# Routing each batch one iteration earlier in a fused adaLN, attention and expert kernel

### Which function is being tuned?

```python
# x: (4, 512, 128) f32; 8 experts, DFF = 256, two experts to a token
mod = (silu(c) @ wmod).reshape(4, 6, 1, 128)
sa, ca, ga, sb, cb, gb = mod[:, 0], ..., mod[:, 5]
ga = (2 * (ga >= 0) - 1) * maximum(abs(ga), 0.25)     # gb likewise
h = layernorm(x) * (1 + ca) + sa
q, k, v = h @ Wq + bq, h @ Wk + bk, h @ Wv + bv
s = where(causal, q @ k.T / sqrt(128), -1e30)
w = exp(s - max(s over both axes)); w = w / sum(w over both axes)
x = x + ga * (w @ v)
h = layernorm(x) * (1 + cb) + sb
topv, topi = top_k(h @ gate_w + gate_b, 2); probs = softmax(topv)
for e in range(8):
    z = (h @ w1[e] + b1[e]) * (h @ w2[e] + b2[e])
    y = silu(z @ wg[e] + bg[e]) @ w3[e] + b3[e]
    out += sum(probs * (topi == e)) * y
x = x + gb * out
```

### Which lines change?

The routing of a batch moves from two iterations after its attention to the next one: batches 0 and 1 are routed in iterations 1 and 2, batch 2 behind the loop, and batch 3 in the first three tiles' steps. The second normalising of batches 0 to 2 goes from ScalarE to VectorE. The first normalising of batches 2 and 3 goes from GpSimd to VectorE and ScalarE, so that GpSimd only subtracts weights and sends. The first scores are issued ahead of v's bias and no longer wait for the gates, whose PSUM bank is another; ScalarE takes the gates' magnitudes. The table of tiles is built two steps later.

```diff
-            return (7, 7, 1, 2)[b]                  # turned2_in
+            return 1 if b < B - 1 else 7
...
-        TABLE_AT = (0, 1, 2, 4)
+        TABLE_AT = (2, 3, 4, 6)
@@ GpSimd
             weights_lo(0)
-            refine1(2, B, 3)
-            normalise1(2)
-            normalise1(3)
             for b in range(2):
                 row_to(b)
             for n in range(1, 2 * NCH):
                 weights_lo(n)
             for b in range(B):
                 send(b)
@@ ScalarE, new order from batch 1 on
+            weights_hi(2)
+            qk_round(1, 0)
+            exps(0)
+            qk_round(1, 1)
+            weights_hi(3)
+            guess1(3)
+            ht_take(2)
+            weights_hi(4)
+            normalise1(3)
+            guess2(0)
+            weights_hi(5)
+            qk_rounds(2)
+            weights_hi(6)
+            exps(1)
+            h2t_take(0)
+            ht_take(3)
+            weights_hi(7)
+            route_rows(0)           # h2_take, gap_exp
+            guess2(1)
+            qk_rounds(3)
+            exps(2)
+            h2t_take(1)
+            route_rows(1)
+            exps(3)
+            guess2(2)
+            h2t_take(2)
+            route_rows(2)
+            guess2(3)
             xt_round(0)
+            normalise2(3)
             xt_round(1)
+            h2t_take(3)
+            expert.load(0)
+            xt_round(2)
+            bias_g(0)
+            expert.load(1)
+            zt_take(0)
+            route_rows(3)
+            nc.scalar.preload_act_table_set("silu_and_others")
+            xt_round(3)
+            for i in range(2, NT + 1):
@@ VectorE, the loop
+            for b in range(1, B - 1):
+                row_max(b)
+                refine2_begin(b - 1)
+                all_max(b)
+                refine2_end(b - 1)
+                less_max(b)
+                normalise2(b - 1)
+                v_take(b + 1)
+                total_inverse(b)
+                logits_begin(b - 1)
+                logits_end(b - 1)
+                attended(b)
+                probs(b - 1)
+                positions(b - 1)
+                if b == 1:
+                    layer2(b)
+            row_max(3)
+            all_max(3)
+            less_max(3)
+            layer2(2)
+            first_tiles_begin()
+            total_inverse(3)
+            refine2_begin(2)
+            refine2_end(2)
+            normalise2(2)
+            attended(3)
+            first_tiles_end()
+            layer2(3)
+            logits_begin(2)
+            logits_end(2)
+            probs(2)
+            refine2_begin(3)
+            refine2_end(3)
+            positions(2)
...
+            xt_rest(2)
+            zt_rest(0)
+            logits_begin(3)
+            first_sum(1)
+            expert.load(2)
+            first_product(1)
+            logits_end(3)
+            xt_rest(3)
+            for i in range(2, NT + 4):
...
+                    zt_rest(i - 1)
+                if i == 2:
+                    probs(3)
+                    positions(3)
@@ TensorE
             project_v(0)
+            scores(0)
+            v_bias(0)
             turn_x(1)
...
+            for b in range(1, B):
                 scores(b)               # with rank(b - 2) after its first block
                 if b + 1 < B:
                     project_qk(b + 1, 0)
                     project_qk(b + 1, 1)
                 turn_max(b)
                 if b == 1:
+                    turn_x(3)
                 spread_max(b)
                 if b + 1 < B:
                     project_v(b + 1)
+                    v_bias(b + 1)
+                    turn_x2(b - 1)
                 values(b)               # with gate(b - 1), turn_h2(b - 1) inside
+            turn_x2(2)
+            gate(2)
+            turn_h2(2)
+            rank(2)
             first_steps()
...
                 turn_rows(0)            # first_steps
                 turn_rows(1)
-                rank(B - 1)
                 up(0)
+                turn_x2(B - 1)
+                turn_rows(2)
+                expert.load(2)
+                turn_z(0)
+                gate(B - 1)
+                turn_h2(B - 1)
+                up(1)
+                turn_rows(3)
...
+            for i in range(2, NT + 3):
...
+                if i == 2:
+                    rank(B - 1)
```

More of the change, by code:

```diff
@@ L489, in weights_lo @@
                 ins.then_inc(w_lo_ready, 1)
[L492 to L523, removed]
             def row_to(b):
@@ L546, in send @@
                             rows[:, b % 2, j, k], None).then_inc(routed[b], 16)
-            weights_lo(0)
-            refine1(2, B, 3)
-            normalise1(2)
-            normalise1(3)
             for b in range(2):
                 row_to(b)
-            for n in range(1, 2 * NCH):
+            for n in range(2 * NCH):
                 weights_lo(n)
@@ L639, in guess2, with normalise1 @@
                 rsqrt_guess(1, slice(b * J, b * J + J), rs2_ready)
+            def normalise1(b):
+                act.wait_ge(norm1_ready, b + 1)
+                act.wait_ge(xt_ps_ready, b - 1)
+                for j in range(J):
+                    n = b * J + j
+                    ins = ac(xn[:, b % 2, j], x[:, b, j], ACT.Identity, bias=nmr[:, 0, n:n + 1],
+                             scale=rstd[:, 0, n:n + 1])
+                ins.then_inc(xn_ready, 1)
             def normalise2(b):
                 act.wait_ge(norm2_ready, 2 * b + 2)
-                if b >= 2:
-                    act.wait_ge(x2t_ps_ready, b - 1)
+                act.wait_ge(x2t_ps_ready, b - 1)
                 for j in range(J):
@@ L675, in gap_exp, with guess1, route_rows @@
                 ac(gap_e[:, blocks], gap[:, blocks], ACT.Exp).then_inc(gap_e_ready, 1)
[L677 to L681, removed]
+            def guess1(b):
+                act.wait_ge(var1_ready, b + 1)
+                rsqrt_guess(0, slice(b * J, b * J + J), rs1_ready)
+            def route_rows(b):
+                h2_take(b)
+                gap_exp(b)
@@ L682, in _, with qk_rounds @@
+            def qk_rounds(b):
+                for n in range(2):
+                    qk_round(b, n)
+            guess1(0)
             ht_take(0)
-            guess1(1, 2, 2)
-            qk_round(0, 0)
-            qk_round(0, 1)
+            guess1(1)
+            act.wait_ge(gates_ps, 1)
+            ac(gates[:], psum[0:B, 3, 0:2 * D].rearrange("p (n d) -> p n d", n=2), ACT.Abs, scale=2.0)                 .then_inc(gates_size, 1)
+            qk_rounds(0)
             weights_hi(0)
+            weights_hi(1)
@@ L687, in _ @@
+            guess1(2)
             ht_take(1)
[L688 to L718, removed]
@@ L745, in silu, with zt_take @@
                 ac(s, psum[:, G, 0:F], ACT.Silu).then_inc(m_s, 1)
[L747 to L750, removed]
+            def zt_take(t):
+                act.wait_ge(m_zt_ps, t + 1)
+                ac(zt_hi[:, t % 2], psum[:, ZT, 0:F], ACT.Copy).then_inc(m_zt_hi, 1)
+            expert.load(0)
[7 more added lines that the diff above has]
+            for i in range(2, NT + 1):
+                if i >= 3:
+                    act.wait_ge(m_s, i - 2)
                     bias_g(i - 2)
@@ L754, in _ @@
                 expert.load(i)
-                if has(i - 1):
-                    act.wait_ge(m_zt_ps, i)
-                    ac(zt_hi[:, (i - 1) % 2], psum[:, ZT, 0:F], ACT.Copy).then_inc(m_zt_hi, 1)
+                zt_take(i - 1)
                 if has(i + 2):
@@ L810, in refine1, with normalise, normalise1, normalise2 @@
                                               op0=ALU.add, op1=ALU.mult))
-                done(vec.scalar_tensor_tensor(out=nmr[:, 0, rows], in0=mv[:, 0, rows, 0], scalar=-1.0,
-                                              in1=rstd[:, 0, rows], op0=ALU.mult, op1=ALU.mult))
+                vec.scalar_tensor_tensor(out=nmr[:, 0, rows], in0=mv[:, 0, rows, 0], scalar=-1.0,
+                                         in1=rstd[:, 0, rows], op0=ALU.mult, op1=ALU.mult).then_inc(norm1_ready, 1)
+            def normalise(layer, b, ready):
+                if b >= 2:
+                    dve.wait_ge((xt_ps_ready, x2t_ps_ready)[layer], b - 1)
+                for j in range(J):
+                    n = b * J + j
+                    ins = vec.tensor_scalar(norms[:, layer, b % 2, j], x[:, b, j], rstd[:, layer, n:n + 1],
+                                            nmr[:, layer, n:n + 1], ALU.mult, ALU.add)
+                ins.then_inc(ready, 1)
+            def normalise1(b):
+                dve.wait_ge(norm1_ready, b + 1)
+                normalise(0, b, xn_ready)
+            def normalise2(b):
+                dve.wait_ge(norm2_ready, 2 * b + 2)
+                normalise(1, b, xn2_ready)
             def refine2_begin(b):
@@ L953, in _, with layer1, layer2, row_max @@
             vec.tensor_copy(c_t[:], psum[:, 7, 0:B]).then_inc(c_t_ready, 1)
-            dve.wait_ge(x_loaded[0], 16)
```

(188 more changed lines are left out.)

72 lines of the change are left out of this document (26 added, 46 removed).

### What does the profiler show before the change?

How to read it: one execution, slowest core, us unless ns; L and a number is a source line. 1 busy time by engine, 2 the same in 40 slices (tenths; PEclk the granted TensorE clock), 3 DMA queues, 4 the chain that set the end, 5 groups by cost and what they waited for, 6 DMA issues and landing times.

```text
span 187.6 us, 4486 instructions
## 1 busy us (share of the span) xinstructions
PE 157.8 (84%) x1027; PEld 130.1 (69%) x1027; DVE 133.9 (71%) x470; ACT 120.0 (64%) x308; POOL 111.3 (59%) x161
## 2 busy tenths in 40 slices
PE   3989999997778366899999999999999999999300
PEld 1535666766567253688799999999999999998100
DVE  1878555578785846788767778888887887774584
ACT  6165849885281616167778878888888888887300
POOL 7167999992777787776435554555444444444800
PEclk9999999999988555579999999999999999999955
DMA  4995956995111125433231221112211651040065
GB/s 144 222 309 171 271 167 197 337 386 186 46 57 59 43 71 115 103 114 101 56 88 56 56 45 54 54 57 59 56 50 46 172 176 30 28 142 16 7 176 159
DMA packets 30383, 21.96 MB, mean 117 GB/s; under 512 B 3194, under 2 KB 29189, under 8 KB 30358
## 3 DMA queue, kind: packets, MB, share of 16 engines
q1 hardware_dynamic: 26502, 16.65, 31.1%
q0 software_dynamic: 2272, 4.24, 6.9%
q10 hardware_dynamic: 1584, 0.79, 1.4%
HBM read 15.78 MB, written 6.34 MB: 118 GB/s over the span
## 4 chain that ended last, share of the span: by engine, by line
PE 61%; DVE 10%; SPq 9%; DMA 8%; issue 6%; ACT 3%; POOL 2%; POOLq 0%; DVEq 0%
PE psum L1350 8%; PE psum L1192 5%; PE psum L1220 5%; PE psum L1381 4%; PE psum L1383 4%; PE psum L1382 4%; PE psum L1127 4%; PE psum L1128 4%; PE psum L1129 4%; PE psum L1371 4%; PE psum L1362 4%; PE psum L1161 3%; SPq L417 2%; SPq L421 2%; DMA wmod<-in_L_wmod_dram 2%
## 5 line engine op out<-in xcount | busy, mean ns | idle before, releaser
L561 POOL DMA_INDIRECT y_rows<-y,xg x39 | 45.3, 1162 | 46.1 <-ACT y L733 45.1
L544 POOL DMA_INDIRECT xs_rows<-rows,pos_i x32 | 31.1, 972 | 12.8 <-issue 9.2
L944 DVE TENSOR_TENSOR h2t<-psum,rec 128x512 f32<-128x512 f32 x39 | 27.0, 692 | 15.0 <-PE psum L1129 14.9
L1381 PE MATMUL psum<-rec,zt_hi 128*128 x78 | 25.8, 331 | 0.1
L1350 PE MATMUL psum<-rec,st 128*128 x156 | 23.7, 275 | 0.6 <-ACT st L741 0.6
L487 POOL TENSOR_TENSOR rec<-raw,rec 128x256 fp32r<-128x256 f32 x32 | 22.2, 734 | 1.0 <-ACT rec L635 1.0
L1383 PE MATMUL psum<-rec,zt_hi 128*128 x78 | 22.2, 284 | 0.0
L1382 PE MATMUL psum<-rec,zt_lo 128*128 x78 | 22.2, 284 | 0.0
L745 ACT ACTIVATE ht<-psum 128x256 f32<-128x256 f32 x39 | 15.0, 384 | 10.0 <-PE psum L1383 9.6
L1350 PEld LDWEIGHTS psum<-rec,st 128*128 128x128 f32 x156 | 20.6, 191 | 0.8 <-issue 0.8
L1127 PE MATMUL psum<-rec,xt 128*128 x39 | 19.8, 507 | 1.4 <-DVE h2t L944 1.4
(11 more groups left out here) (191 smaller groups left out, 362.1 us busy)
## 6 DMA issues: line engine op xcount, KB each, us to landing
xg<-xs_rows SPq DMA_DIRECT2D x39, 65.0 KB, 1.9
raw<-in_L_ffn_w_dram SPq DMA_DIRECT2D x8, 256.0 KB, 4.4
raw<-in_L_ffn_wg_dram SPq DMA_DIRECT2D x4, 512.0 KB
rec<-in_L_ffn_b_dram SPq DMA_DIRECT2D x2, 1024.0 KB, 6.9
raw<-y_rows SPq DMA_DIRECT2D x3, 512.0 KB, 4.3
x<-in_L_attn_x_dram SPq DMA_DIRECT2D x4, 256.0 KB, 4.3
rec<-in_L_ffn_w_dram SPq DMA_DIRECT2D x2, 512.0 KB, 6.5
rec<-in_L_ffn_bg_dram SPq DMA_DIRECT2D x1, 1024.0 KB, 10.1
```

The costliest lines, as they stand in the source:

```text
L544: nc.gpsimd.indirect_dma_start(xs_rows, bass.IndirectOffsetOnAxis(pos_i[:, n:n + 1].bitcast(U32), axis=0), rows[:, b % 2, j, k], None).the ...
L561: nc.gpsimd.indirect_dma_start(y_rows, bass.IndirectOffsetOnAxis(xg[:, t % XR, AT_TO:AT_TO + 1].bitcast(U32), axis=0), y[:, t % YR], None, ...
L944: vec.tensor_tensor(x12[:], psum[:, UP], b12, ALU.add).then_inc(m_x12, 1)
L1381: mm(acc, hi, w_hi, start=False, stop=False, skip_group_check=True)
```

### How fast was the old version?

| what | us |
|---|---|
| median of 3 runs | 189.47 (188.57 to 189.61) |
| the profiled execution's own time | 189.34 |
| its span in the trace | 187.6 |
| TensorE busy | 157.8 |
| VectorE busy | 133.9 |
| ScalarE busy | 120.0 |
| GpSimd busy | 111.3 |

### Did it help?

Change in run time: +5.5%.

The changed kernel took 199.86 us (median of 4 runs, 198.61 to 201.01) against 189.54 us before: a ratio of 1.055, 95% interval 1.045 to 1.064. The profiled execution took 198.61 us, its span is 196.9 us against 187.6.

What follows compares the result with a forecast made beforehand. The prediction took the relay from attention into the expert tiles as the bound, with tile 9's arrival moving the end nearly one for one: 72 + 12.8 + 2.8 = 87.6 us, 5.0 us earlier, so 184.5 us, range 180.8 to 188.8.

Steps and rivals of the forecast that it cites:

- Sends one iteration earlier bring the first tile 7 us earlier: Relay into the expert tiles: positions of batches 0 and 1 about 9 us earlier, first tile about 7 us earlier, near 63 us.
- The turns and gates that move into other iterations were given no price: Attention iterations: TensorE carries the moved turns and gates; the forecast states no time for them.
- VectorE's second normalising costs little, because TensorE carries the moved turns and gates meanwhile: Attention iterations: second normalising of batches 0 to 2 on VectorE costs little beside TensorE's moved work; no size given.
- First scores ahead of v give about 1 us: Attention: issuing scores ahead of v gives perhaps 1 us of the first tile's gain of about 7 us.
- Row numbers of batch 3 at 72 us: Routing after tile 1's product: positions of batch 3 complete at an estimated 72 us, against 73.8 us before.
- One way to end slower: Woven stage stretches, batch 3's positions come at 76 us, new wait lowers the clock: about 192 us; chance of slower 0.13.
- Tile 9 comes 15.6 us after them, behind a wait of some 3 us: Sends and landing 12.8 us, reloading 2.8 us: tile 9 at 87.6 us, 5.0 us earlier; TensorE waits some 3 us.

### Why was the prediction wrong?

The main cause of the measured loss of 10 us is the earlier routing itself, from which the prediction expected its gain. With the change's other two parts alone (first scores ahead of v, GpSimd without normalising) the kernel took 191.9 us; with the earlier routing added to them, and the last routing still ahead of the tiles, it took 200.8 us. So about 8 us come with the earlier routing and 2.4 with the other two parts. Part of that hangs on GpSimd's subtraction of the weights, which slows VectorE: with the subtraction cut to one column of 256 in both, the two kernels took 189.5 and 195.0 us.

*Sends one iteration earlier bring the first tile 7 us earlier.* This step failed first. It took the landing of GpSimd's row transfers for what held the first tile (tile 0), and so expected that tile near 63 us. TensorE's timeline of the kernel before says otherwise:

```profile
50.15 1.06 PE L1243 MATMUL psum<-gate_w,h2t 128*128 128x8 f32 x8 [0.87 <-ACT h2t L655]
...
53.78 0.38 PE L1205 MATMUL psum<-rowsum,ones 128*128 128x1 f32 x2 [1.11 <-ACT ex L629]
...
69.04 0.42 PE L1289 MATMUL psum<-before,ones_bf 128*128 128x256 bf16 x1
70.35 0.45 PE L1276 MATMUL psum<-ident,xg 128*128 128x128 f32 x1 [0.89 <-DMA xg<-xs_rows]
```

TensorE waited 0.89 us for the first tile; the routing of the last batch, its waits included, and the clearing of a PSUM bank stood in front of it until 69.46 us. No earlier send could have given more than that 0.89 us as long as that routing stood in front. The change does let tile 0 pass batch 3's routing, but the attention ended 4.7 us later and batch 2's routing still stood between, so that tile 0 came at 70.05 us instead of 70.35. The sends didn't gain what was expected either: row numbers of batches 0 and 1 were to come some 9 us earlier, and came 3.3 and 1.9 us earlier (42.45 us instead of 45.78, 54.15 instead of 56.00), because the iteration after which batch 0's now come ended 6.3 us later than before.

*The turns and gates that move into other iterations were given no price.* Wrong: of the 4.7 us by which the attention ended later, 2.5 us lie in its iterations 1 to 3. (The other 2.2 lie before the first addition and are gone with GpSimd's subtraction cut to one column of 256: 24.1 us.) Up to the additions of the four attention results, and from the last to the row numbers of batch 3, the kernels took, in us:

| kernel | to the first addition | iteration 1 | iteration 2 | iteration 3 | from there to row numbers of batch 3 |
|---|---|---|---|---|---|
| before | 24.89 | 9.63 | 11.84 | 12.53 | 14.92 |
| the other two parts alone | 27.26 | 9.45 | 10.75 | 13.21 | 15.00 |
| the same, subtraction cut | 24.28 | 10.69 | 10.65 | 13.26 | 14.92 |
| and earlier routing, last routing in front, subtraction cut | 25.32 | 12.41 | 11.66 | 11.09 | 17.38 |
| the same, subtraction whole | 28.19 | 15.45 | 11.70 | 12.04 | 17.39 |
| the change | 27.10 | 13.73 | 11.63 | 11.12 | 20.91 |

(In the third line, iteration 1 holds a wait of ScalarE of 2.35 us for a weight's DMA; in the fourth, one of 0.97 us reaches into it.) Iteration 1 had no time to give: TensorE waited 0.37 us in it before. Turning, gating and turning back a batch is work that iterations 2 and 3 did before, partly in the shadow of the waits for maximum and exponentials. Put into iteration 1 it lengthens that iteration, and iteration 3 keeps waits with nothing to fill them. In TensorE's timeline of the changed kernel:

```profile
34.67 0.66 PE L1271 MATMUL psum<-ident,norms 128*128 128x128 f32 x4 [1.26 <-DVE norms L806]
...
56.40 0.27 PE L1236 MATMUL psum<-ident,mx 128*1 128x128 f32 x1 [1.58 <-DVE mx L968]
57.04 0.38 PE L1240 MATMUL psum<-gmx,ones 1*128 1x1 f32 x2 [0.37 <-DVE gmx L972]
59.12 0.47 PE L1244 MATMUL psum<-rowsum,ones 128*128 128x1 f32 x2 [1.70 <-ACT ex L592]
...
68.83 0.19 PE L1301 MATMUL psum<-member,before 128*128 128x40 bf16 x1 [2.51 <-DVE member L875]
...
98.79 0.33 PE L1314 MATMUL psum<-ident,xg 128*128 128x128 f32 x1 [2.92 <-DMA xg<-xs_rows]
```

The three waits from 56.40 to 59.12 us make 3.65 us in iteration 3; before, the waits there (gate, maximum, exponentials) made 0.87 + 0.37 + 1.11 = 2.35 us, with more work in the iteration. And the tail didn't shrink: batches 2 and 3 are still routed behind the attention, batch 2's turning now behind the values instead of inside them, and batch 3's refining behind all but the last step of batch 2's routing. With the last routing in front, that tail took 17.4 us against 14.9. TensorE's turning of batch 3 in that kernel (subtraction cut) and before:

```profile
68.67 1.12 PE L1273 MATMUL psum<-ident,norms 128*128 128x128 f32 x4 [2.60 <-ACT norms L619]
```

```profile
64.44 1.11 PE L1234 MATMUL psum<-ident,norms 128*128 128x128 f32 x4 [0.74 <-ACT norms L648]
```

It starts 8.2 us after the attention's end instead of 5.6. The table also parts the two costs. With the last routing in front, the earlier routing lengthens the tail by 2.4 or 2.5 us whether GpSimd subtracts or not. The three iterations together it lengthens by 5.8 us with the subtraction whole (39.2 against 33.4 us), but only by 0.6 us with the subtraction cut (35.2 against 34.6), or up to 2.0 us if the longer wait for a weight in the latter is taken off. So the work moved between iterations is dear where VectorE is slowed and the clock falls, and cheaper by far without. About 1 us of each difference lies before the first addition, where no routing stands, and isn't the routing's.

*VectorE's second normalising costs little, because TensorE carries the moved turns and gates meanwhile.* Wrong as well. In the change, batch 0's takes 2.50 us beside GpSimd's subtraction, and TensorE waits 1.26 us for it; batch 2's, with no subtraction beside it, takes 1.23 us. With the subtraction cut and the last routing in front, batch 0's takes 1.11 us too:

```profile
30.58 1.11 DVE L807 TENSOR_SCALAR norms<-x,rstd,nmr 128x128 f32<-128x128 f32 x4
```

Short refining operations of batch 2's first normalising, which the change also gave to VectorE, take 0.65 us beside the subtraction instead of 0.16. With the first normalising of batches 2 and 3 put back on GpSimd, which then subtracted late and without a gap, one 128x128 operation of the second normalising took 10.07 us and the kernel 206.3 us.

*First scores ahead of v give about 1 us.* Right where nothing slows VectorE: with the subtraction cut, the kernel with the other two parts alone has the first addition 0.8 us earlier than the kernel before with the same cut (24.28 against 25.05). In the change VectorE's slowed refining of batch 2 stands between the maximum over rows and the maximum over all, and the addition comes 2.2 us later instead.

*Row numbers of batch 3 at 72 us.* They came at 84.5 us. The attention's 4.7 us are one part; the other is that in the woven stage, where the last routing alternates with the first tiles, they wait for tile 1, whose first product came 5.9 us after tile 0's, against 2.8 before. One way to end slower had been named: this stage stretches, row numbers come at 76 us, the new wait lowers the clock again, 192 us in all. That happened, and it is the smaller part, 3.5 of the 9.3 us by which the traced run grew: from the attention's end to tile 9 the change took 1.5 us longer, and after the wait the granted clock was 0.57 from 100 to 104 us, in a stretch of tiles that took 2.0 us longer than before. (With the first normalising back on GpSimd, a wait of 2.98 us in the same place was followed by a clock of 1.00, and the stretch took 83.2 us against 83.1 before.) The attention's 4.7 us were not in that warning.

*Tile 9 comes 15.6 us after them, behind a wait of some 3 us.* Right: 98.79 - 84.49 = 14.3 us, with a wait of 2.92 us. The sends took the path that was summed; the table of tiles, which the sum left out, ended 0.3 us after them.

What stays open: 1.06 us of the loss lies behind the last matmul (13.01 us instead of 11.95). There the last scatter takes longer, in the chain that ended last before and after:

```profile
177.29 2.13 DMA y_rows<-y,xg
```

```profile
186.09 2.87 DMA y_rows<-y,xg
```

This end took 13.0 to 13.5 us in all six kernels whose GpSimd doesn't normalise and 11.7 to 12.0 us in all four whose GpSimd does, so it goes with that part of the change and not with the routing; why isn't known. Two of the changed kernel's four runs took 2 us longer at a lower mean clock (0.885 and 0.901 against 0.919). That would fit a clock that falls in the attention, as it did with the last routing in front (0.63 from 38 to 46 us), but no trace of those two runs exists.

### What carries over to other kernels?

Before moving work earlier, look at the one row in which the engine that sets the end meets the result, and read how long it waited there: here 0.89 us, whatever the chain behind it looked like. Move work into iterations that wait, not out of them, and count the waits of each iteration apart. Before giving VectorE an operation that reads and writes SBUF, look at what GpSimd does in the same microseconds.

### What did the runs show of the hardware that was not expected?

One 128x128 operation of VectorE, 0.33 us at its fastest, took 10.07 us and ended with a run of 24 subtractions that GpSimd issued back to back; in the changed kernel four of the same kind, also beside a long run of subtractions, took 2.50 us together. So the same pair of operations can share the time or shut one out, and what decides between them is not shown. Other VectorE operations kept their times in the same microseconds: the maximum over 1,280 columns of PSUM took 1.49 us with and without the subtraction.

In one kernel a wait of TensorE of 1.63 us in the attention was followed by a stretch of 8 us at a mean granted clock of 0.63, with TensorE busy all through it; in another a wait of 1.26 us in the same place was not (1.00). In front of tile 9 a wait of 2.92 us was followed by a clock of 0.57 over 4 us, and in another kernel one of 2.98 us was not (1.00). So the length of a wait alone doesn't tell, in these traces, whether the clock falls.
